# A two-block transformer kernel: the first stage's table made alone, its loads split over two queues, its projections begun after two of four sequences

**Profile.** The page is one execution under the profiler, slowest core; times in us unless marked ns, Lnnn a source line. Parts: engine busy times, 40 slices in busy tenths (PEclk is TensorE's granted clock), DMA queues, the critical chain, the costliest instruction groups (busy, mean ns, idle before and its releaser), DMA issues. The chain is left out here.

```text
span 3572.8 us, 119419 instructions
## 1 busy us (share of the span) xinstructions
PE 3467.6 (97%) x39445; PEld 3194.4 (89%) x39445; DVE 2591.2 (73%) x6880; ACT 2783.7 (78%) x11281; POOL 2126.3 (60%) x2247
## 2 busy tenths in 40 slices
PE   7999999999999999999989999999999999999989
PEld 6999999999999999989978888888888888888889
DVE  6777777786666666677777777777777777777742
ACT  6888888888888888875567777777788888888867
POOL 3444444444444444443377777777777777777732
PEclk9999999999999999999999999999999999999999
DMA  6000000000000000000000000000000000000001
GB/s 144 0 0 0 0 0 0 0 18 2 0 0 0 0 0 0 0 24 0 17 2 0 0 0 0 0 0 0 1 2 0 0 0 0 0 0 0 1 15 33
DMA packets 33096, 23.16 MB, mean 6 GB/s; under 512 B 13087, under 2 KB 29535, under 8 KB 32991
## 3 DMA queue, kind: packets, MB, share of 16 engines
q1 hardware_dynamic: 32991, 21.81, 2.4%
HBM read 17.61 MB, written 4.19 MB: 6 GB/s over the span
## 5 line engine op out<-in xcount | busy, mean ns | idle before, releaser
L578 ACT ACTIVATE probs<-bank,neg_max 128x128 f32<-128x128 f32 (+1 forms) x4096 | 1438.2, 380 | 111.2 <-DVE neg_max L823 106.4
L404 POOL TENSOR_TENSOR probs<-probs,inv_sum 128x1024 f32<-128x1024 f32 (+1 forms) x512 | 943.7, 1843 | 766.7 <-DVE inv_sum L830 766.7
L578 ACT ACTIVATION_READ_ACCUMULATOR probs<-bank,neg_max 128x1 f32 x4096 | 914.3, 223 | 0.0
L823 DVE TENSOR_REDUCE neg_max<-bank 128x4 f32<-128x512 f32 (+1 forms) x1024 | 654.7, 660 | 192.0 <-PE bank L1096 178.3
L863 DVE TENSOR_TENSOR rot_mul<-bank,turns 128x512 f32<-128x512 f32 (+1 forms) x1024 | 647.7, 673 | 16.4 <-PE bank L1054 4.4
L587 ACT ACTIVATE probsT<-bank 120x512 f32<-120x512 f32 (+1 forms) x640 | 372.8, 611 | 309.7 <-PE bank L1106 309.4
L1106 PE MATMUL bank<-ident,probs 128*128 128x128 f32 (+1 forms) x4096 | 587.7, 276 | 6.0 <-POOL probs L404 3.5
L422 POOL TENSOR_TENSOR qT<-rot_mul 128x512 f32<-128x512 f32 x256 | 329.2, 1286 | 345.4 <-DVE rot_mul L863 345.3
L1119 PE MATMUL bank<-probsT,v 128*64 128x128 f32 (+1 forms) x8192 | 505.4, 276 | 4.8 <-ACT probsT L587 4.2
L1129 PEld LDWEIGHTS bank<-w_o,oT 128*128 128x128 f32 x4096 | 487.1, 192 | 20.4 <-DVE oT L844 2.5
L1129 PE MATMUL bank<-w_o,oT 128*128 128x128 f32 x4096 | 499.4, 275 | 1.8 <-DVE oT L844 0.9
(11 more groups left out here) (111 smaller groups left out, 6858.5 us busy)
## 6 DMA issues: line engine op xcount, KB each, us to landing
out<-x_all SPq DMA_DIRECT2D x64, 64.0 KB, 1.6
ctx_all<-in_ctx SPq DMA_DIRECT2D x1, 2880.0 KB, 33.0
rot_mul<-in_L_xcond_q SPq DMA_DIRECT2D x2, 512.0 KB, 5.4
w_o<-in_L_xcond_o_w SPq DMA_DIRECT2D x2, 512.0 KB, 12.6
rot_mul<-in_L_xcond_sa_wkv SPq DMA_DIRECT2D x2, 512.0 KB, 4.0
w<-in_L_xcond_ff_w SPq DMA_DIRECT2D x3, 256.0 KB, 4.1
rot_mul<-in_L_xcond_ca_wkv SPq DMA_DIRECT2D x2, 384.0 KB, 4.5
x_all<-in_x SPq DMA_DIRECT2D x1, 512.0 KB, 4.5
```

Of the source, the lines that this page charges most:

```text
L404: pool.tensor_tensor(pg, pg, r, ALU.mult).then_inc(p_ready, 1)
L578: last = act.activation(probs[:, c_, k, 0:nk], bank[c_][:, k * nk:(k + 1) * nk], ACT.Exp, bias=neg_max[:, par, h:h + 1], accum_out=row_sum ...
L823: dve.tensor_reduce(neg_max[:, par, HC * c_:HC * c_ + HC], bank[c_][:, 0:HC * st["nk"]].rearrange("p (h j) -> p h j", h=HC), AX_X, ALU.max ...
```

**Timings so far.**

| | before |
|---|---|
| time, median of 3 | 3574.27 us (3573.22 to 3574.57) |
| the profiled execution's own time | 3574.56 us |
| its span in the trace | 3572.8 us |
| PE busy | 3467.6 us (97%) |
| ScalarE (ACT) busy | 2783.7 us (78%) |
| VectorE (DVE) busy | 2591.2 us (73%) |
| GpSimd (POOL) busy | 2126.3 us (60%) |
| HBM read | 17.61 MB |

**Reference program.**

```
for each of 64 sequences:
  h = norm(x) * (1 + cond@W_n1[:, :D] + b) + (cond@W_n1[:, D:] + b)      # stage 0's table
  x = softmax((h@q1)(h@k1).T / 8) (h@v1) @ o1 + x                         # stage 0
  h = norm(x) with table n2;  x = attention(h, context) + x               # stage 1
  h = norm(x) with table n3;  x = (a * gelu(g)) @ w2 + x, [a, g] = h@w1+b # stage 2
  h = norm(x) with table g1, b1; x = rotary attention(h, h) + x           # stage 3
  h = norm(x) with table g1, b1; x = rotary attention(h, norm(context)) + x  # stage 4
  h = norm(x) with table g2, b2; x = gelu(h@w1 + b) @ w2 + x              # stage 5
```

**Patch.** The loads needed by stage 0's table (condition, two sequences of `x`, the table's weights and bias) go first; the rest of the first eight sequences, the six other table weights and v's weights follow. The ACT queue issues q's and k's weights and six bias columns. PE does 12 and 14 transposes of the identity while it has nothing else. Stage 0's table is made alone; the other products are made after the first two turns, copied from PSUM to SBUF, and turned into tables by DVE at the end of step 0. The low part of v moves from DVE to POOL. The first q/k products begin when two sequences are turned instead of four (in stage 3 too), and the other two turns come between the two halves. The one semaphore `rot_done` of the rotary stages becomes four, so PE has four waits there where it had one. `lead` is 2 and `fore` is 0, with which the steps' own order stays as it was.

```diff
+WARM = (12, 14)
...
+        ada_w, at = {ADA[0]: probs[:, 0, :, :].rearrange("p h j -> p (h j)")[:, 0:2 * D]}, 0
+        for n in ADA[1:]:
+            ada_w[n] = w1_place[:, at:at + t[n].shape[1]]
...
+        ada_sums = w1_place[:, 0:8 * NB]
...
+                st["lead"], st["fore"] = (2, 0)
...
 # SP
-                sp.dma_start(x[:, 0:few, :], x_in[:, 0:few, :]).then_inc(ld_x0, DMA_INC)
-                load_raw(0)
                 sp.dma_start(cond[:, :], t["cond_1024"]).then_inc(ld_cond, DMA_INC)
-                for n in ADA + tuple(ada_cols):
-                    load(n, ld_cond)
+                sp.dma_start(x[:, 0:2, :], x_in[:, 0:2, :]).then_inc(ld_x0, DMA_INC)
+                load(ADA[0], ld_n1)
+                load("L0_xcond_n1_b", ld_n1_b)
+                sp.dma_start(x[:, 2:few, :], x_in[:, 2:few, :]).then_inc(ld_x4, DMA_INC)
+                for n in ADA[1:]:
+                    load(n, ld_ada)
+                for m in "v":
+                    src = parted[0]["raw"][m]
+                    sp.dma_start(raw_w(parted[0], m)[0:src.shape[0], :], src).then_inc(ld_raw[m], DMA_INC)
+                for n in ada_cols[ACT_COLS:]:
+                    load(n, ld_cols)
...
 # ACT
-                        for i, m in enumerate("qkv"):
-                            part_hi(st, m, i)
+                        for m in "qk":
+                            act.dma_start(raw_w(st, m), st["raw"][m]).then_inc(ld_raw[m], DMA_INC)
+                        for n in ada_cols[:ACT_COLS]:
+                            with nc.allow_non_contiguous_dma(reason="bias columns"):
+                                act.dma_start(BCOL[n][:, :], t[n].rearrange("(c p) -> p c", p=BCOL[n].shape[0])).then_inc(
+                                    ld_cols, DMA_INC)
                         act.wait_ge(condT_ready, 1)
                         act.activation(condT[:, :], bank[0][:, 0:NB], ACT.Copy).then_inc(condT_copied, 1)
-                        act.wait_ge(ada_done, 5)
-                    for b in range(SLOTS):
+                        for i, m in enumerate("qk"):
+                            part_hi(st, m, i)
+                        act.wait_ge(n1_done, 1)
+                    for b in range(2):
                         modulate(st, b, b, 4 + b)
+                    if st["s"] == 0:
+                        part_hi(st, "v", 2)
+                        act.wait_ge(ada_ready, 1)
+                        act.activation(ada_sums, bank[3][:, 0:8 * NB], ACT.Copy).then_inc(ada_copied, 1)
                     if not st["rot"]:
-                        for half in range(2):
+                        for i in range(QK):
+                            copy_qk(st, st, 0, 0, 0, i, 4 + i)
+                    for b in range(2, SLOTS):
+                        modulate(st, b, b, FED_BANK[b])
...
 # DVE
+            def first_table():
+
+                dve.wait_ge(ld_n1_b, DMA_INC)
+                dve.wait_ge(n1_ready, 1)
+                bias = BCOL["L0_xcond_n1_b"]
+                dve.tensor_scalar(scale_tab[:, 0, :], bank[2][:, 0:NB], bias[:, 0:1], 1.0, ALU.add, ALU.add)
+                dve.tensor_scalar(shift_tab[:, 0, :], bank[2][:, NB:2 * NB], bias[:, 1:2], None, ALU.add).then_inc(n1_done, 1)
...
                     if st["s"] == 0:
                         dve.wait_ge(ld_x0, DMA_INC)
-                        for b in range(SLOTS + 1):
+                        for b in range(2):
                             input_statistics(b)
+                        first_table()
                     for b in range(2):
                         layer_norm(st, b, b)
...
+                    if st["s"] == 0 and isinstance(b, int) and b == 0:
+                        other_tables()
...
 # PE
-            pe.wait_ge(ld_cond, DMA_INC * N_COND)
+            for _ in range(WARM[0]):
+                pe.transpose(bank[7][:, 0:P], ident[:, :], ident[:, :])
+            pe.wait_ge(ld_cond, DMA_INC)
             pe.transpose(bank[0][:, 0:NB], cond[:, :], ident[0:NB, 0:NB]).then_inc(condT_ready, 1)
+            pe.wait_ge(ld_n1, DMA_INC)
             pe.wait_ge(condT_copied, 1)
...
+            for a in range(2):
+                last = pe.matmul(bank[2][:, a * NB:(a + 1) * NB], ada_w[ADA[0]][:, a * D:(a + 1) * D], condT[:, :],
+                                 start=True, stop=True)
+            last.then_inc(n1_ready, 1)
+            for _ in range(WARM[1]):
+                pe.transpose(bank[7][:, 0:P], ident[:, :], ident[:, :])
+
+            def other_products():
+
+                pe.wait_ge(ld_ada, DMA_INC * (len(ADA) - 1))
...
                     wait(pe, x_done, st["first"])
-                    pe.wait_ge(lo_done, 3 * parted.index(st) + 3)
-                    for b in range(SLOTS):
-                        turn(st, b, b % 2, 4 + b)
...
+                    for b in range(2):
+                        turn(st, b, b, FED_BANK[b])
+                    if st["s"] == 0:
+                        other_products()
+                    pe.wait_ge(lo_done, 3 * parted.index(st) + (1 if st["s"] == 0 else 3))
+                    for e in range(st["lead"]):
...
+                            project_qk(st, e % 2, e - e % 2, i, 4 + i)
+                        if e == 0:
+                            for b in range(2, SLOTS):
+                                turn(st, b, b % 2, FED_BANK[b])
...
 # PE, rotary scores
-                pe.wait_ge(rot_done, b * QK + (st["rfirst"] + 2 - slot % 2) * QK)
+                for i in range(QK):
+                    pe.wait_ge(rot_done[i], b + (st["rfirst"] + 2 - slot % 2))
```

More of the change, by code:

```diff
@@ L137, in two_blocks_kernel @@
                "L1_xcond_g1_w", "L1_xcond_b1_w", "L1_xcond_g2_w", "L1_xcond_b2_w")
[L138 to L141, removed]
+        ada_w, at = {ADA[0]: probs[:, 0, :, :].rearrange("p h j -> p (h j)")[:, 0:2 * D]}, 0
+        for n in ADA[1:]:
+            ada_w[n] = w1_place[:, at:at + t[n].shape[1]]
             at += t[n].shape[1]
-        cond, condT = probs_flat[0:NB, at:at + D], probs_flat[:, at + D:at + D + NB]
-        gain, offset = (probs_flat[:, at + D + i * NB:at + D + (i + 1) * NB] for i in (1, 2))
+        cond, condT = probs[0:NB, 1, 0, 0:D], w2_place[:, 0, 0:NB]
+        gain, offset = w2_place[:, 1, 0:NB], w2_place[:, 2, 0:NB]
+        ada_sums = w1_place[:, 0:8 * NB]
         bank = [ctx.enter_context(nc.psum_tensor(f"bank{i}", [P, BANK], F32)) for i in range(8)]
-        ld_cond, ld_x0, ld_x, ld_c, ld_tab = sem("ld_cond"), sem("ld_x0"), sem("ld_x"), sem("ld_c"), sem("ld_tab")
+        ld_cond, ld_n1, ld_n1_b = sem("ld_cond"), sem("ld_n1"), sem("ld_n1_b")
+        ld_ada, ld_cols, ld_x4 = sem("ld_ada"), sem("ld_cols"), sem("ld_x4")
+        ld_x0, ld_x, ld_c, ld_tab = sem("ld_x0"), sem("ld_x"), sem("ld_c"), sem("ld_tab")
         ld_w = [sem(f"ld_w{s}") for s in range(STAGES)]
@@ L163, in two_blocks_kernel @@
         xb_ready, w_ready, x_done = sem("xb_ready"), sem("w_ready"), sem("x_done")
-        qk_ready, v_ready, rot_done = sem("qk_ready"), sem("v_ready"), sem("rot_done")
+        qk_ready, v_ready = sem("qk_ready"), sem("v_ready")
+        rot_done = [sem(f"rot_done{i}") for i in range(QK)]
         qk_copied = [sem(f"qk_copied{i}") for i in range(QK)]
@@ L236, in seq @@
             return tensor[:, bass.ds(b, 1), :].rearrange("p o d -> p (o d)")
+        FED_BANK = (4, 5, 0, 1)
         HEAD, TAIL = 2, 6
@@ L265, in emptied @@
             if name in ("V0", "V1"):
-                return off(st, b, 0) and (v_copied[i], b + (k0 + 1))
+                return off(st, b, st["fore"]) and (v_copied[i], b + (k0 + 1 + st["fore"]))
             if name in ("Q0", "Q1", "Q2", "Q3"):
-                return (not isinstance(b, int) or off(st, b, 2 - b % 2)) and (qk_copied[i], b + (k0 + 3))
-            return off(st, b, SLOTS) and (h_ready, b + (s0 + SLOTS + 1))
+                return (not isinstance(b, int) or items(st, b, b % SLOTS)) and (qk_copied[i], b + (k0 + st["lead"] + 1))
+            return off(st, b, SLOTS + st["fore"]) and (h_ready, b + (s0 + SLOTS + st["fore"] + 1))
         def off(st, b, k):
@@ L279, in off, with items @@
             return other and (other, (b + k) % NB)
+        def items(st, b, slot):
+            half = (slot + st["lead"]) % 2
+            pair = off(st, b, st["lead"] - half)
+            return pair and (pair[0], st, b + st["lead"], half, (slot + st["lead"] - half) % SLOTS)
         def earlier(st, b, slot, k):
@@ L348, in _ @@
                 for s in range(1, STAGES):
+                    if s == 2:
+                        sp.wait_ge(ada_done, 4)
                     for n in load_order[s]:
@@ L404, in normalize, with lo_of_values @@
                 pool.tensor_tensor(pg, pg, r, ALU.mult).then_inc(p_ready, 1)
+            def lo_of_values():
+                rows = stages[0]["raw"]["v"].shape[0]
+                pool.wait_ge(hi_done, 3)
+                pool.wait_ge(lo_done, 2)
+                hi, lo = (w_part[stages[0]["place"]]["v", part][0:rows, :] for part in ("hi", "lo"))
```

(152 more changed lines are left out.)

65 lines of the change are left out of this document (38 added, 27 removed).

**Outcome.** Run time stayed within half a per cent, down by 0.24%.

| | before | after |
|---|---|---|
| median of 10 runs | 3573.88 us | 3564.65 us |
| lowest to highest | 3573.03 to 3574.57 | 3563.21 to 3568.04 |
| ratio, 95% interval | | 0.9976 [0.9967, 0.9985] |
| the profiled execution's own time | 3574.56 us | 3567.30 us |
| its span | 3572.8 us | 3565.3 us |

The change made the kernel 9.2 us faster (0.24 to 0.26% by the medians and the ratio: 9.23 / 3573.88 = 0.26%). The profiled execution after the change is among the longer ones, so the two spans differ by only 7.5 us.

A forecast was written before the change was run, and what follows sets the result against it. The way to the first scores was taken to bound the kernel, PE setting the pace from there. 12 (first scores) - 1 (tables) + 1 (stage 3's prologue) - 1 (waits) gave 11 to 12 us gained: 3562 us, range 3556 to 3568.

The forecast's parts named there:

- main cause: Start-up, stage 0: first scores at about 22.5 us instead of 34.72 us, 12 us gained, moving the end nearly one for one.
- needs two sequences instead of four: 1 us gained: Prologue of stage 3: it needs two sequences instead of four after the change, 1 us gained.
- held by ACT, which issues eight loads: Start-up: first table near 8 us, held by ACT, which issues eight loads before it copies the turned condition.
- both sequences turned and modulated at about 11 us: Start-up, after the first table: two turns and modulations bring the two sequences to about 11 us.
- the forecast 14: Start-up: wait for the other six table weights and their products ends near 14 us, the guess for the first q/k product.
- the stretch from the first q/k product to the first scores: Start-up: kept at 8.6 us, with the gain of a busy PE set against two more copies on ACT.
- the four tables in VectorE's first step, 1 us: DVE's step 0: four other tables add some 2.5 us of work, DVE's slack takes part; 1 us charged.
- The extra waits of PE: Rotary sequences: three extra waits each, mostly falling where PE waits for POOL anyway; charge 0 to 3 us, 1 in the sum.
- The way to the other side, 13 us: Rotary stages: three extra waits cost PE 0.1 us in each of 128 sequences, nothing absorbs them; time 3575 us.

**Why the prediction came out in its range, and which steps missed.**

The prediction was 3562 us in a range of 3556 to 3568 us; measured 3564.65 us. The direction and the main cause were right. Stage 3's prologue came out the wrong way, and that the total still came so near is in part luck.

- **Main cause.** The start-up sets when the first scores begin, and everything behind it shifts with it. Scores began at 21.79 us instead of 34.72 us, 12.93 us earlier (12 forecast), and the last scores of stage 1 still came 13.0 us earlier. The strongest part is that stage 0's table is made alone: with all tables put back ahead of the first turn, loads and identity turns as changed, the first scores fell back to 30.80 us and the kernel took 3574.12 us beside 3574.44 us before the change. Beside another execution of the changed start-up code, in which TensorE also ran the other tables' products at its lower pace, the first q/k product came 6.2 us later (21.37 - 15.18): that is the tables' part of the 12.93. What that kernel kept at the first scores, 3.9 us (34.72 - 30.80), goes with the loads, the two sequences instead of four and the identity turns together; they were not taken apart further. The rest, 2.8 us, goes with TensorE's pace, which in the changed kernel's profiled execution was the higher one from the other tables' products on; in the other execution of the same code the first scores came 1.9 us later (23.72 - 21.79).
- **Failed step: stage 3's prologue "needs two sequences instead of four: 1 us gained".** The first products there did come 1.0 us earlier relative to the turns, but 3.3 us were lost in the prologue as a whole. The step followed PE alone. GpSimd's program has the low parts of sequences 2 and 3 ahead of the first rotation's sums; since their turns moved behind 24 products, GpSimd idled 6.36 us and VectorE 4.47 us. With only GpSimd's order mended, the prologue took 19.92 us instead of 23.58 us (20.30 before the change), and the kernel took 3562.03 us. The Trainium skill's page "PSUM — Partial Sum Buffer", section "Engine vs sequencer instructions", says that the queues of ScalarE, VectorE and GpSimd are strictly first in, first out; the trace agrees, with rotated products ready for about the last 3 us of GpSimd's 6.36 us of idling.
- **Failed reason: the first table is "held by ACT, which issues eight loads".** It was made at 8.88 us (8 forecast), but ACT had copied the turned condition by 6.30 us. PE then waited for the table's weights (2.5 us, to 7.65 us), and VectorE for the table's bias (1.08 us, to 8.88 us). With all loads on one queue the weights landed 2.2 us after their issue instead of 5.6 us, and the table was made at 6.37 us, so q's and k's loads on the second queue delayed it. That mattered little: with one queue PE then waited until 11.15 us for the other tables' weights, and the first scores came at 22.11 us. The Trainium skill's page "DMA: Bandwidth & Descriptors", section "Issuing engines are not separate DMA queues", says that transfers started by different engines share the same 16 engines and that a second issuer saves only issue time; the trace agrees, with the first table 2.5 us later on two queues.
- **Left out: what the identity turns hold back.** The forecast had both sequences turned and modulated at about 11 us. The second group of identity turns kept PE until 11.55 us, though both normalized sequences were ready by 9.9 us, and the modulations ended at 13.57 us. It cost nothing that shows: without these turns the first turn came at 9.60 us, but PE then waited until 11.74 us for the other tables' weights. In the changed kernel the first q/k product came at 14.25 us, near the forecast 14.
- **Luck: the stretch from the first q/k product to the first scores.** It was kept at the 8.6 us of before, and took 7.54 us (21.79 - 14.25) with TensorE at its higher pace. In the execution with GpSimd's order mended, whose first 2.1 us of it went at the lower pace, it took 8.54 us (23.72 - 15.18).
- **Oversized charge: the four tables in VectorE's first step, 1 us.** Measured 0: from the first scores to the second step's it is 10.24 us, and from there to the third step's 12.11 us, both before and after.
- **The extra waits of PE.** Forecast 0 to 3 us, with 1 in the sum, for three more waits per rotary sequence. From the first to the last rotary scores it is 1626.1 us before and 1626.9 us after, and 1625.7 to 1626.9 us in the four other kernels with the four semaphores, so no cost stands clear of the variation. The way to the other side, 13 us, did not come.
- **The sum.** The forecast's terms, 12 - 1 + 1 - 1, make 11 us; 3562 us lies 12.3 us below the 3574.27 us of before, so it went beyond its own terms. In the traces 12.9 us gained in stage 0 and 3.3 us lost in stage 3 make 9.6 us, beside 9.2 us by the medians. The agreement is loose: 1.9 us of the 12.9 are the pace at the start of one execution, and the same execution lost 2.2 us to the clock at stage 5 and ended 7.5 us ahead.

**What to carry to other kernels.**

When a start-up is reordered on one engine, walk every other engine's program through the new order: an engine that takes its work in order waits at the first entry that became late, with ready work behind it. What stands ahead of the first useful product is worth its full time when the steps behind it are bound by one full engine; split off what the first stage needs, and the rest can cost nothing where another engine has slack, as it did here with VectorE busy for 30.60 of 40 us. A second load queue should first be asked what its transfers will slow.

**What the runs showed of the hardware.**

TensorE's pace at the start differs between executions of the same code. In the changed kernel's profile the first q/k products of 128x256 start 0.12 us apart from the second on; in the profile with GpSimd's order mended they start 0.21 us apart until 17.25 us; in both, PE had done the same identity turns. These are TensorE's two levels, 2.4 and 1.2 GHz: in stage 3 of the changed kernel the same products step by 0.21 us in a window with granted clock 0.50 (1765.6 to 1769.6 us) and by 0.12 us in one with 1.00 (1770.5 to 1772.1 us). At the start the granted clock column reads 1.00 at either pace in these two profiles (1.00 from 15.2 to 17.2 us with steps of 0.21 us), so the steps between matmuls show the level there and the column does not. With all loads on one queue the column reads 0.51 from 13 to 16 us, with steps of 0.21 us behind table products that had run at the higher pace: the identity turns do not fix the level. The first scores moved from 21.79 to 23.72 us with the pace. The Trainium skill's page "TensorE: Matmul & The Clock Gate", section "What's actually happening", says that the number of slow matmuls at a start varies from run to run; the first two traces agree.

The changed kernel's runs spread over 4.8 us (3563.21 to 3568.04), those of the kernel before over 1.5 us. The start's pace (1.9 us) and the clock at the starts of stages 2 (1.0 us) and 5 (2.2 us) differ between the profiled executions; whether they make the whole spread was not tried.
